# Attention with single PSUM banks: four for the scores, three for the maxima, one maximum instruction per head

### Which function is being tuned?

```python
qkv = h @ W_qkv + b_qkv
qkv = qkv.reshape(b, l, 3, H, D)
q, k, v = (qkv[:, :, 0], qkv[:, :, 1], qkv[:, :, 2])
scale = D ** (-0.5)
scores = jnp.einsum('blhd,bmhd->bhlm', q * scale, k)
attn = jax.nn.softmax(scores, axis=-1)
o = jnp.einsum('bhlm,bmhd->blhd', attn, v).reshape(b, l, c)
return o @ W_proj + b_proj
```

### What was edited?

The score ring has 4 single banks instead of 3, and the maxima ring 3 single banks instead of 2 slots of two; `av` keeps its bank, so all 8 are used before and after. Each head's maxima tile has its own place in the ring, its own semaphore count and its own reduction instruction over 512 elements; before, one instruction reduced both heads' 1024 elements to two columns. Both slots of a pair are asked for ahead of its first matmul. The other users of the maxima ring (values, tokens, projection, maxima transpose) now share three slots.

```diff
-NST = 3
+NST, NMX = 4, 3
...
                 if bm < B:
-                    yield "mx", bm, pm, 2 * (U % 2) + i
+                    for par in range(2):
+                        yield "mx", bm, pm, 2 * (U % 2) + i, par
...
-        mx_slots = [ps(f"mx{i}", (128, 1024)) for i in range(2)]
+        mx_slots = [ps(f"mx{i}") for i in range(NMX)]
...
             def max_slot(key):
                 n = MM[key]
-                if n >= 2:
-                    pe.wait_ge(s_mmr, n - 1)
-                return mx_slots[n % 2]
+                if n >= NMX:
+                    pe.wait_ge(s_mmr, n - NMX + 1)
+                return mx_slots[n % NMX]
...
-                to = max_slot(("mx", b, p, t))
+                to = [max_slot(("mx", b, p, t, par)) for par in range(2)]
                 for par in range(2):
                     at0 = 64 * par
-                    mm = pe.matmul(to[:, par * 512:(par + 1) * 512], QS[at0:at0 + KS_ROWS, b % 2, p, t * 128:(t + 1) * 128],
-                                   KS[at0:at0 + KS_ROWS, b % 2, p, :], start=True, stop=True)
-                mm.then_inc(s_mm, 1)
+                    pe.matmul(to[par][:], QS[at0:at0 + KS_ROWS, b % 2, p, t * 128:(t + 1) * 128],
+                              KS[at0:at0 + KS_ROWS, b % 2, p, :], start=True, stop=True).then_inc(s_mm, 1)
...
             def take_max(b, p, t):
-                key = ("mx", b, p, t)
-                dve.wait_ge(s_mm, MM[key] + 1)
-                at0 = 4 * (p % 2) + t
-                dve.tensor_reduce(MX[:, (4 * b + p // 2) % 2, :].rearrange("p (i j) -> p i j", i=2)[:, :, at0:at0 + 1].squeeze(2),
-                                  mx_slots[MM[key] % 2][:].rearrange("p (i k) -> p i k", i=2), AX_X, ALU.max,
-                                  negate=True).then_inc(s_mmr, 1)
+                for par in range(2):
+                    n, at0 = MM["mx", b, p, t, par], 8 * par + 4 * (p % 2) + t
+                    dve.wait_ge(s_mm, n + 1)
+                    dve.tensor_reduce(MX[:, (4 * b + p // 2) % 2, at0:at0 + 1], mx_slots[n % NMX][:], AX_X, ALU.max,
+                                      negate=True).then_inc(s_mmr, 1)
```

More of the change, by code:

```diff
@@ L697, in lead_of @@
 def lead_of(prepared):
-    firsts = [("mx", p, t) for p in range(2) for t in range(NT)] + [("maxT",)]
-    values, rest = [("v", t) for t in range(NT)], [("mx", p, t) for p in range(2, LEAD) for t in range(NT)]
+    firsts = [("mx", p, t, par) for p in range(2) for t in range(NT) for par in range(2)] + [("maxT",)]
+    values, rest = [("v", t) for t in range(NT)], [("mx", p, t, par) for p in range(2, LEAD) for t in range(NT) for par in range(2)]
     return firsts + values + rest if prepared else values + firsts + rest
@@ L707, in max_ring @@
         if what[0] == "mx":
-            yield "mx", 0, what[1], what[2]
+            yield ("mx", 0, *what[1:])
         elif what[0] == "v":
@@ L1187, in scores_for_max @@
                         pe.wait_ge(s_q0[i], 16 * Q_DMAS[i])
-                to = max_slot(("mx", b, p, t))
+                to = [max_slot(("mx", b, p, t, par)) for par in range(2)]
                 for par in range(2):
                     at0 = 64 * par
-                    mm = pe.matmul(to[:, par * 512:(par + 1) * 512], QS[at0:at0 + KS_ROWS, b % 2, p, t * 128:(t + 1) * 128],
-                                   KS[at0:at0 + KS_ROWS, b % 2, p, :], start=True, stop=True)
-                mm.then_inc(s_mm, 1)
+                    pe.matmul(to[par][:], QS[at0:at0 + KS_ROWS, b % 2, p, t * 128:(t + 1) * 128],
+                              KS[at0:at0 + KS_ROWS, b % 2, p, :], start=True, stop=True).then_inc(s_mm, 1)
             def transpose_maxima(b, g):
-                pe.wait_ge(s_mmr, gathered(("mx", b, 2 * g + 1, NT - 1)))
+                pe.wait_ge(s_mmr, gathered(("mx", b, 2 * g + 1, NT - 1, 1)))
                 pe.transpose(max_slot(("maxT", b, g))[0:16, 0:128], MX[:, (4 * b + g) % 2, :], ident[:]).then_inc(s_mm, 1)
@@ L1231, in _ @@
                 if what[0] == "mx":
-                    scores_for_max(0, *what[1:])
+                    if what[3] == 0:
+                        scores_for_max(0, *what[1:3])
                 elif what[0] == "v":
@@ L1314, in maxima_row @@
                 dve.wait_ge(s_mm, n + 1)
-                dve.tensor_scalar(MT[:, k % 2, :], mx_slots[n % 2][0:16, 0:128], 1.0 / ROW_ONE, None, ALU.mult).then_inc(s_mmr, 1)
+                dve.tensor_scalar(MT[:, k % 2, :], mx_slots[n % NMX][0:16, 0:128], 1.0 / ROW_ONE, None, ALU.mult).then_inc(s_mmr, 1)
             def v_rows(b, t):
@@ L1323, in v_rows @@
                 dve.wait_ge(s_mm, n + 1)
-                dve.scalar_tensor_tensor(V[:, b % 2, t, :, 0:D], mx_slots[n % 2][:, 0:C].rearrange("p (h d) -> p h d", d=D), 1.0 / WS,
+                dve.scalar_tensor_tensor(V[:, b % 2, t, :, 0:D], mx_slots[n % NMX][:, 0:C].rearrange("p (h d) -> p h d", d=D), 1.0 / WS,
                                          bv[:].rearrange("p (h d) -> p h d", d=D), ALU.mult, ALU.add).then_inc(s_mmr, 1)
@@ L1329, in o_rows @@
                 n = MM["tok", b, t]
-                o = mx_slots[n % 2][:, 0:512].rearrange("p (h e) -> p h e", e=32)
+                o = mx_slots[n % NMX][:, 0:512].rearrange("p (h e) -> p h e", e=32)
                 if NT * b + t >= 2:
@@ L1342, in branch @@
                 dve.wait_ge(s_mm, n + 1)
-                dve.scalar_tensor_tensor(y[:, t % 2, :], mx_slots[n % 2][:, 0:C], 1.0 / WS, bp[:], ALU.mult, ALU.add).then_inc(s_mmr, 1)
+                dve.scalar_tensor_tensor(y[:, t % 2, :], mx_slots[n % NMX][:, 0:C], 1.0 / WS, bp[:], ALU.mult, ALU.add).then_inc(s_mmr, 1)
             def low(r):
@@ L1391, in _ @@
                 if what[0] == "mx":
-                    take_max(0, *what[1:])
+                    if what[3] == 0:
+                        take_max(0, *what[1:3])
                 elif what[0] == "v":
```

### What does the profiler show before the change?

The page is one execution under the profiler, slowest core; times in us unless marked ns, Lnnn a source line. Parts: engine busy times, 40 slices in busy tenths (PEclk is TensorE's granted clock), DMA queues, the critical chain, the costliest instruction groups (busy, mean ns, idle before and its releaser), DMA issues. The chain is left out here.

```text
span 1947.1 us, 28399 instructions
## 1 busy us (share of the span) xinstructions
PE 1673.3 (86%) x10090; PEld 807.3 (41%) x10090; DVE 1185.4 (61%) x2547; ACT 1037.5 (53%) x1950; POOL 462.1 (24%) x755
## 2 busy tenths in 40 slices
PE   7899976788876996888876999999999688887798
PEld 2335624223322663323323666666666222232465
DVE  4566634777773674677764774455544676675465
ACT  1311103576773663676774654555556477766454
POOL 1111133325433014325433000000003234353100
PEclk9999998799997998899998999999999799999799
DMA  5130002111101103011102101010101111010000
GB/s 149 34 76 1 1 1 79 44 27 31 38 1 31 50 1 86 21 26 29 38 1 57 60 1 61 1 61 3 33 1 34 52 38 33 18 26 29 1 16 35
DMA packets 43389, 64.49 MB, mean 33 GB/s; under 512 B 12920, under 2 KB 30976, under 8 KB 43250
## 3 DMA queue, kind: packets, MB, share of 16 engines
q1 hardware_dynamic: 38450, 59.82, 11.3%
q0 software_dynamic: 4800, 2.87, 0.6%
HBM read 38.76 MB, written 2.39 MB: 21 GB/s over the span
## 5 line engine op out<-in xcount | busy, mean ns | idle before, releaser
L1306 DVE TENSOR_REDUCE a_minus_max<-a_mx 128x2 f32<-128x1024 f32 x384 | 466.9, 1224 | 186.3 <-PE a_mx L1191 181.7
L1075 ACT ACTIVATE a_exp_scores<-a_st 128x512 f32<-128x512 f32 x768 | 417.2, 598 | 159.1 <-PE a_st L1208 147.3
L1878 DVE TENSOR_TENSOR m_hidden_parts<-m_hidden,m_hidden_parts 128x512 f16<-128x512 f32 x216 | 148.8, 690 | 304.3 <-ACT m_hidden L1691 304.1
L1691 ACT ACTIVATE m_hidden_parts<-m_hidden,mlp_b 128x512 f16<-128x512 f32 x216 | 148.3, 686 | 195.7 <-PE m_hidden L81 195.5
L81 PE MATMUL m_hidden<-h_mlp_parts,w_parts 128*128 128x512 f16 x864 | 216.0, 387 | 19.9 <-PEq L821 19.9
L1752 PE MATMUL m_out<-m_w_even,m_hidden_parts 128*128 128x288 f16 x1728 | 231.6, 286 | 0.0
L1208 PE MATMUL a_st<-q_stack,k_stack 55*128 55x512 f16 x768 | 153.6, 392 | 76.7 <-ACT a_exp_scores L1075 73.5
L1220 PE MATMUL a_av<-a_exp_scores,a_v_with_ones 128*32 128x512 f32 x1536 | 212.5, 628 | 2.5 <-ACT a_o_T L1082 2.5
L1191 PE MATMUL a_mx<-k_stack,q_stack 54*128 54x512 f16 x768 | 156.0, 401 | 53.6 <-DVE a_minus_max L1306 33.1
L1752 PEld LDWEIGHTS m_out<-m_w_even,m_hidden_parts 128*128 128x128 f16 x1728 | 168.7, 98 | 64.2
L1208 PEld LDWEIGHTS a_st<-q_stack,k_stack 55*128 55x128 f16 x768 | 41.9, 93 | 298.5 <-ACT a_exp_scores L1075 194.7
(11 more groups left out here) (286 smaller groups left out, 2466.3 us busy)
## 6 DMA issues: line engine op xcount, KB each, us to landing
k_stack<-qk_parts SPq DMA_DIRECT2D x252, 36.0 KB
raw_weights<-in_w SPq DMA_DIRECT2D x6, 1152.0 KB, 5.7
q_stack<-qk_parts SPq DMA_DIRECT2D x108, 54.0 KB
ada_weights<-in_ada_w SPq DMA_DIRECT2D x2, 1944.0 KB, 15.4
raw_weights<-in_w SPq DMA_DIRECT2D x3, 1296.0 KB, 6.2
m_w_raw<-in_w SPq DMA_DIRECT2D x3, 1296.0 KB, 6.5
raw_weights<-in_qkv_w SPq DMA_DIRECT2D x3, 864.0 KB, 5.3
raw_weights<-in_w SPq DMA_DIRECT2D x18, 144.0 KB, 6.2
```

The source lines that it names most:

```text
L1075: act.activation(E[:, U % 2, hd, :], st_slots[n % NST][:], ACT.Exp, scale=float(D) ** -0.5 / ROW_ONE).then_inc(s_str, 1)
L1306: dve.tensor_reduce(MX[:, (4 * b + p // 2) % 2, :].rearrange("p (i j) -> p i j", i=2)[:, :, at0:at0 + 1].squeeze(2), mx_slots[MM[key] % 2] ...
L1691: a = act.activation(to, hb[f % 3][:], ACT.Gelu_apprx_tanh, bias=b1[:, n, f:f + 1], scale=1.0 / WS)
L1878: dve.tensor_tensor(Hs[:, 1, f % 3, :], g32[:, F % 2, :], Hs[:, 0, f % 3, :], ALU.subtract).then_inc(s_hs, 1)
```

### How long did it take before?

| what | value |
|---|---|
| time, median of 3 | 1946.73 us |
| profiled execution, its own time | 1948.81 us |
| profiled execution, span | 1947.1 us |
| TensorE matmul busy | 1673.3 us (86%) |
| VectorE busy | 1185.4 us (61%) |
| ScalarE busy | 1037.5 us (53%) |
| GpSimd busy | 462.1 us (24%) |
| score matmuls, first and last start | 353.1 and 1795.7 us |

### Faster or slower?

Change in run time: -0.54%.

The changed kernel takes 1937.08 us, the median of 5 runs (1935.05 to 1941.46), against 1947.29 for the kernel before in the same series. The ratio is 0.9946, with a 95% interval of 0.992 to 0.9971: about 10 us, or 0.5%, faster, where 26 us had been forecast. The profiled execution took 1941.46 us, its span is 1939.7.

The account below looks back on a forecast made before the run. The prediction took TensorE's one program order, held up by ScalarE and VectorE, to bound the attention halves. Gains of 42 us less 16 of losses gave 26 off 1947: 1921 us, range 1897 to 1947.

Parts of the forecast that it names:

- The q/k units: Attention units with a q/k tile: 0.46 us wait for ScalarE mostly removed, 45 units at 0.4 giving 18 us.
- The units with value, token and projection tiles: Attention units carrying these side tiles, taken as bound by TensorE: the fourth score bank gains about 9 us.
- the fuller units: Attention units with side tiles, said to be bound by TensorE and to be where the change gains.
- new waits: Waits the change newly causes for VectorE, put at 10 us of loss in the sum.
- The h chunk units: Attention units with a transposed h chunk, taken as bound by TensorE: gain of about 10 us.
- The last batch's units without maxima: Units of the last batch that run no maxima: gain of 5 us.
- Ahead of the loops: Maxima ahead of the attention loop, 12 per half at 0.16 us: a loss of 6 us.
- The straight line: VectorE reduction of 512 elements, estimated between 288 and 1024: about 690 ns, two 1.38 us in place of 1.22.
- The wait of about 0.5 us in plain units: Next maxima pair waits for the pair before's first reduction, about 0.5 us, replacing the 0.62 us score wait.
- The strongest way to the other side: Shallower maxima ring: TensorE waits 0.4 us more in each of 192 units, gains halved, ending near 1980; slower 0.11.

### Why was the prediction right in direction and wrong in size?

**The main cause.** The change has two sides, a fourth bank in the ring of score tiles, and a ring of three single banks for the maxima in place of two double slots. The second took back most of what the first gave. With three banks in each ring the kernel takes 1957.5 us; the change, four and three, takes 1937.1; the kernel before 1945 to 1947. So the score bank brings about 20 us, and the maxima side, as changed, costs about 12. With the extra bank given to the maxima instead (three and four) the kernel takes 1911.5. TensorE keeps one program order, and a wait taken out ahead of the scores (idle time 76.7 to 23.3 us) came back ahead of the maxima matmuls (53.6 to 98.4 us).

**Luck in the measured 10 us.** The kernel gained 16.3 us in its units (spells of 4 heads by 128 keys, 16 to a batch), lost 9.2 ahead of the loops, and gained 5.0 to 6.3 in the last two units of each attention half. The last came with TensorE's granted clock, which was 0.69 to 0.72 there before and 0.82 or 1.00 after. No term of the prediction stood for it, and why the clock differs was not looked into. Without it the gain would have been about half.

**The q/k units.** The prediction gave 18 us for the wait of 0.46 us in the 45 units with a q/k tile. In 36 of them it shrank or vanished: 18 went from 4.25 to 3.77 us, the others by 0.2 to 0.5, 15.1 us together. (VectorE, put at 3.2 us of such a unit, was busy for 2.8 of it before.) The other nine, the first of each batch (unit 2), rose by 1.7 together, most of it in batch 0 (5.19 to 5.60 us). In the later batches such a unit lost a wait of 0.69 us for ScalarE and got one of 0.52 us for GpSimd, which makes the last piece of h that the first q/k tile reads:

```profile
857.70 1.51 PE L81 MATMUL a_st<-h_att_parts,w_att_parts 128*126 128x512 f16 x6 [0.52 <-POOL h_att_rest L780]
```

The mechanism was right where the bank was the limit, and the term is 13.4 us.

**The units with value, token and projection tiles.** This is the step that failed. The prediction called the fuller units, these and those with an h chunk, "bound by TensorE", and gave these 9 us of gain. Units 7 to 15 of the first three batches became 4.4 us slower together (307.3 to 311.7), and units 2 to 9 of the last, which are a mix, stayed the same. Even with the 10 us that the sum set aside for new waits put wholly on these units, they came out 3.3 lower. What bounds them is the path from a maxima pair through its reductions to the next pair, since a token or value tile stands between them in the ring. It shows in three runs: with reductions over 448 keys a unit with token and projection tiles fell from 4.68 to 4.55 us, with 256 keys to 4.15, and with a fourth maxima bank, at 512 keys, to 4.03. A TensorE busy for most of such a unit is not a TensorE without a wait in it: in the trace before the change TensorE already stood 0.32 us in such a unit ahead of the maxima matmul, released by the reduction. The changed kernel asks for both banks of a pair ahead of its first matmul; whether asking for the second one later would give part of this back was not run.

**The h chunk units.** 10 us were forecast for the units with a transposed piece of h, and units 0 and 1 gave 3.2. The first of each pair gained 0.49 us, but the second lost 0.14. These are not bound by TensorE either. Here is one unit 1 of the changed kernel (start:end, us, busy us of PE, PEld, DVE, ACT and POOL with counts, granted clock, DMA share and GB/s):

```profile
851.56:855.23 3.67, 2.86 (x22) 1.07 (x21) 2.87 (x5) 3.67 (x8) 1.23 (x2) 1.00 0.00 0
```

ScalarE is busy for all of its 3.67 us and TensorE for 2.86; a bank cannot shorten it. The third kind, unit 15, is counted among units 7 to 15 above and lost 0.06 to 0.09.

**The last batch's units without maxima.** 5 us were forecast for them; units 10 to 13 gave 4.0. There the score ring acts alone, and the fourth bank does what it should.

**Ahead of the loops.** Forecast 6 us more, measured 9.2, of which 7.0 in the first eight pairs of each half. The prediction priced only the longer reductions; the shallower ring also leaves VectorE idle for 0.17 us in each of these pairs, and the reductions of before overlapped when they ran in a row (1.14 us each, not 1.22).

**The length of the reductions.** The straight line between 288 and 1024 elements gave 690 ns, and 685 was measured. But two in a row take 1.28 to 1.29 us and not 1.38, so VectorE's total rose by 25.2 us (466.9 to 492.1) and not by 60. The pair was priced too dear by 0.1 us; in the sum that price stands only in the 6 us ahead of the loops.

**The wait of about 0.5 us in plain units** was foreseen and came: 0.65 us ahead of the second maxima pair, in place of the 0.62 ahead of the scores. The plain unit went from 2.76 to 2.80 us (2.85 in batch 0), as good as nothing, as forecast (whose 2.77 is 563.93 less 561.17, so 2.76).

**The strongest way to the other side**, 0.4 us more in each of 192 units with the gains cut to half, did not come in this size: from a maxima pair to the next the token units lost 0.14 us, and 0.05 on the whole unit. But it named the right wait. Its own sum is off: 192 times 0.4 is 77 us, and with half the gains and the 6 us ahead of the loops that ends near 2009, not 1980. In sum the units gave 16.3 us where the terms, with 10 us of new waits taken off, gave 32.

### What carries over to other kernels?

Before a bank is moved from one ring to another, write down for each kind of work which bank the next tile takes, with the side tiles that go through the same ring: three banks with pairs and a single tile in between hold no more than one pair and that tile. A coarse slot of two banks gives both back at its last read; the same memory cut into single banks with one read each took this kernel from 1945.0 to 1911.5 us, 26 of the 33 us in its units and 8 with a higher granted clock at the ends of the halves, and needed no bank from the other side. Before a unit is called bound by an engine, look for a wait of that engine in it, and for what ends the wait. Where one engine issues for two rings in a fixed order, price a wait that is taken out by the next wait in that order, not by its own length.

### What did the runs show of the hardware?

One maximum reduction from PSUM took 419 ns for 256 elements, 619 for 448, 685 for 512 and, over two heads, 1224 for 1024: about 1.04 ns per element and some 155 ns on each instruction. The Trainium skill, "VectorE: DVE Perf Modes", the section on the TRN2 errata, gives (N+151)/0.96 ns for a two-input fp32 add; as an estimate from it, 1024 and 512 elements take 1224 and 691 ns, and the reductions here, another instruction, agree within 1%.

In a row, the instructions overlap: eight of 1024 elements in 9.14 us are 1.14 each where one shows 1.22, and four of 512 in 2.54 are 0.635 each where one shows 0.685. The cost of cutting one instruction in two was 0.06 us for the pair inside the loops (1.23 to 1.29), less than half of the fixed part.

The granted clock can differ at one place of nearly the same program: the last two units of an attention half took 8.3 to 8.4 us at 1.00, 9.6 to 9.7 at 0.82 and 10.6 to 11.1 at 0.69 to 0.72.
